# A transformer block with a routed expert layer on one core: late norms, routing groups and the shared expert are laid out anew over the engines

**Profile.** How to read it: one execution, slowest core, us unless ns; L and a number is a source line. 1 busy time by engine, 2 the same in 40 slices (tenths; PEclk the granted TensorE clock), 3 DMA queues, 4 the chain that set the end, 5 groups by cost and what they waited for, 6 DMA issues and landing times. The chain is left out here.

```text
span 1115.6 us, 18636 instructions
## 1 busy us (share of the span) xinstructions
PE 928.6 (83%) x4782; PEld 656.5 (59%) x4782; DVE 849.9 (76%) x2403; ACT 571.5 (51%) x1441; POOL 772.0 (69%) x991
## 2 busy tenths in 40 slices
PE   1678999999999999999989888999986527899970
PEld 0345766666676667666666656666654314577750
DVE  3688888888888888888989898988893566644435
ACT  2336556666566665666656664656654422233320
POOL 3577777677777677777777766788986447557770
PEclk9988999999999999999999999999997857999995
DMA  9997000000000000000000000000000001144438
GB/s 241 253 195 65 1 1 1 2 1 1 1 1 1 1 1 1 1 1 1 1 1 2 1 1 1 11 10 11 12 10 10 1 10 51 61 123 136 137 94 233
DMA packets 67345, 47.15 MB, mean 42 GB/s; under 512 B 22386, under 2 KB 58658, under 8 KB 67114
## 3 DMA queue, kind: packets, MB, share of 16 engines
q1 hardware_dynamic: 52792, 32.77, 13.6%
q0 software_dynamic: 4608, 9.51, 2.5%
q10 hardware_dynamic: 9842, 3.69, 1.4%
HBM read 24.71 MB, written 21.23 MB: 41 GB/s over the span
## 5 line engine op out<-in xcount | busy, mean ns | idle before, releaser
L1140 POOL TENSOR_TENSOR kv<-qk,v 128x1024 f32<-128x1024 f32 x128 | 252.0, 1969 | 4.7 <-DVE qk L1538 3.8
L1238 PE MATMUL ps<-kv,tri 128*128 128x384 f32 (+1 forms) x768 | 248.8, 461 | 0.0
L1544 DVE TENSOR_TENSOR prod<-ps,qk 128x1152 f32<-128x1152 f32 x128 | 173.1, 1352 | 51.7 <-PE ps L1238 51.3
L1238 PEld LDWEIGHTS ps<-kv,tri 128*128 128x128 f32 x768 | 139.8, 196 | 71.0 <-issue 5.7
L1552 DVE TENSOR_REDUCE red<-prod 128x144 f32<-128x1152 f32 x128 | 173.2, 1353 | 4.4
L1287 PE MATMUL ps<-x1T,w 128*128 128x512 f32 x256 | 135.6, 612 | 8.7 <-ACT hT L1413 5.2
L1276 PE MATMUL ps<-w,hT 128*128 128x128 f32 x1024 | 129.4, 281 | 6.4 <-DVE y L1589 6.4
L1276 PEld LDWEIGHTS ps<-w,hT 128*128 128x128 f32 x1024 | 123.7, 198 | 18.0 <-issue 18.0
L1384 ACT ACTIVATE rl<-ps 128x256 f32<-128x256 f32 x128 | 48.7, 380 | 135.3 <-PE ps L1226 135.1
L779 POOL DMA_INDIRECT expert_out_scratch<-kv,dest_u x80 | 76.6, 958 | 47.2 <-DVE kv L973 27.4
L1226 PE MATMUL ps<-wqkv,xT 128*128 128x384 f32 x256 | 108.9, 508 | 0.0
(11 more groups left out here) (221 smaller groups left out, 2116.5 us busy)
## 6 DMA issues: line engine op xcount, KB each, us to landing
kv<-expert_in_scratch SPq DMA_DIRECT2D x16, 330.0 KB, 3.2
expert_in_scratch<-room SPq DMA_DIRECT2D x16, 325.0 KB, 13.0
expert_out_scratch<-room SPq DMA_DIRECT2D x4, 1024.0 KB, 12.3
mod<-mod_scratch SPq DMA_DIRECT2D x1, 2304.0 KB, 8.9
x_wide<-in_L_attn_x_dram SPq DMA_DIRECT2D x8, 256.0 KB, 6.3
ewg<-in_L_ffn_w_gate_dram SPq DMA_DIRECT2D x16, 88.0 KB
expert_out_scratch<-kv,dest_u POOLq DMA_INDIRECT x80
w<-in_L_attn_W_dram SPq DMA_DIRECT2D x1, 1024.0 KB, 9.8
```

The source lines that it names most:

```text
L1140: pool.tensor_tensor(kv[:, n, 0:HD * D].rearrange("p (e h d) -> p e h d", e=HD, h=H), qk[:, n, 1, :].rearrange("p (h d) -> p h d", h=H).un ...
L1238: mm = pe.matmul(ps_cum[:, j, 0:columns], tri[:, :], kv[:, n, j * CB:j * CB + columns], start=True, stop=True)
L1544: dve.tensor_tensor(prod[:, :].rearrange("p (b e c) -> p b e c", b=3, e=3), ps_cum.rearrange("p b (e c) -> p b e c", e=3), qk[:, n, 0, :]. ...
```

**Timings so far.**

- median of 3 runs: 1119.1 us (1118.72 to 1120.69)
- profiled execution, its own time: 1117.32 us
- its span in the trace: 1115.6 us
- TensorE busy: 928.6 us (83%)
- VectorE busy: 849.9 us (76%)
- ScalarE busy: 571.5 us (51%)
- GpSimd busy: 772.0 us (69%)
- granted TensorE clock, mean: 0.946

**Computes.**

```python
x                                    # 8 rows x 512 tokens x 128 features, float32
mod = silu(c) @ wmod                 # per row: sa, ca, ga, sb, cb, gb
h = ln(x) * (1 + ca) + sa
for l in range(4):                   # 16 heads of 8, FF 512
    h = h + causal_linear_attention(h) @ Wo[l] + bo[l];  h = ln(h)
    h = ln(h + gelu(h @ W1[l] + b1[l]) @ W2[l] + b2[l])
x = x + ga * ln_f(h)                 # "f" norm
h = ln(x) * (1 + cb) + sb            # "g" norm
p = softmax(h @ router_w + router_b) # 16 experts, top 2, capacity 640 each
x = x + gb * (h + shared_mlp(h) + routed_experts(h, p))
```

**Change tried.** The scaling product of the f and g norms of rows 0 to 2 (and of f of row 3) stays on VectorE; the add behind it goes to GpSimd, a step later. The late rows' norms leave ScalarE out: VectorE subtracts the mean and multiplies by the scale into PSUM (centre), and, when GpSimd has the root, multiplies by it and adds (finish). Rows 0 to 2 form one routing group in place of two, and logits are read from PSUM by VectorE without a copy; 24 scatters of these rows keep to the loop, at other quarters, and GpSimd's tail begins with eight of row 3. The shared expert's rows 0 and 1 are put between the last rows' routing; its residual is added by a third product with the identity on TensorE, ScalarE copies the sum out, and VectorE scales and adds it during the experts.

```diff
...
-        F_STATS = {(19, 1): (0,), (21, 1): (1,), (23, 1): (2,), (31, 1): (3,), (32, 2): (4,), (33, 0): (5,), (34, 0): (6,)}
-        F_ROOT = {(19, 3): (0,), (21, 3): (1,), (23, 3): (2,), (31, 2): (3,), (33, 0): (4, 5), (34, 0): (6,)}
-        F_NORM = {(20, 0): (0,), (22, 0): (1,), (24, 0): (2,), (31, 3): (3,), (33, 0): (4,), (33, 2): (5,), (34, 0): (6,)}
-        F_APPLY = {(20, 1): (0,), (22, 1): (1,), (24, 1): (2,), (31, 3): (3,), (33, 0): (4,), (33, 2): (5,), (34, 2): (6,)}
-        G_STATS = {(20, 2): (0,), (22, 2): (1,), (24, 2): (2,), (32, 0): (3,), (33, 0): (4,), (33, 2): (5,), (34, 2): (6,)}
-        G_ROOT = {(20, 3): (0,), (22, 3): (1,), (24, 3): (2,), (32, 1): (3,), (33, 1): (4,), (34, 0): (5,)}
-        G_NORM = {(21, 1): (0,), (23, 1): (1,), (25, 1): (2,), (32, 1): (3,), (33, 3): (4,), (34, 0): (5,)}
-        G_APPLY = {(21, 2): (0,), (23, 2): (1,), (25, 2): (2,), (32, 2): (3,), (33, 3): (4,), (34, 2): (5,)}
-        LOOP_TURN = {(22, 0): (0,), (24, 0): (1,), (26, 0): (2,)}
-        LOOP_LOGITS = {(22, 1): (0,), (24, 1): (1,), (26, 1): (2,)}
-        DRAIN_LOGITS = {(33, 0): (3,), (34, 0): (4,)}
-        ROUTE_SHIFT = {(24, 2): (0,), (26, 2): (1,), (34, 2): (2,)}
-        ROUTE_EXP = {(25, 0): (0,), (27, 0): (1,), (34, 2): (2,)}
-        ROUTE_FIRST = {(25, 1): (0,), (27, 1): (1,), (34, 3): (2,)}
-        ROUTE_SECOND = {(25, 2): (0,), (27, 2): (1,), (34, 3): (2,)}
-        ROUTE_WEIGHTS = {(25, 3): (0,), (27, 3): (1,), (34, 3): (2,)}
-        LOOP_COUNTS = {(26, 0): (0,), (28, 0): (1,)}
-        ROUTE_PLACE = {(26, 1): (0,), (28, 1): (1,)}
-        LOOP_ROWS = len(LOOP_LOGITS)
-        LOOP_GROUPS = len(LOOP_COUNTS)
-        SCATTER_FROM = 27
+        F_STATS = {(19, 1): (0,), (20, 1): (1,), (21, 1): (2,), (31, 1): (3,)}
+        F_ROOT = {(19, 3): (0,), (20, 3): (1,), (21, 3): (2,), (31, 3): (3,)}
+        F_NORM = {(20, 0): (0,), (21, 0): (1,), (22, 0): (2,), (32, 0): (3,)}
+        F_MULT = {(20, 1): (0,), (21, 1): (1,), (22, 1): (2,), (32, 1): (3,)}
+        F_ADD = {(21, 1): (0,), (22, 1): (1,), (23, 1): (2,), (32, 2): (3,)}
+        G_STATS = {(21, 2): (0,), (22, 2): (1,), (23, 2): (2,)}
+        G_ROOT = {(21, 3): (0,), (22, 3): (1,), (23, 3): (2,)}
+        G_NORM = {(22, 0): (0,), (23, 0): (1,), (24, 0): (2,)}
+        G_MULT = {(22, 1): (0,), (23, 1): (1,), (24, 1): (2,)}
+        G_ADD = {(23, 1): (0,), (24, 1): (1,), (25, 1): (2,)}
+        LOOP_TURN = {(24, 0): (0,), (25, 0): (1,), (26, 0): (2,)}
+        LOOP_LOGITS = {(24, 1): (0,), (25, 1): (1,), (26, 1): (2,)}
+        LOOP_COUNTS = {(28, 0): (0,), (28, 1): (1,)}
+        LOOP_SCATTERS = {(28, 3): 2, (29, 1): 2, (29, 3): 2, (30, 1): 2, (30, 3): 2, (31, 1): 2, (31, 3): 2, (32, 1): 4, (32, 2): 2, (33, 1): 4}
+        LOOP_ROWS = 3
+        NORM_ROWS = 4
+        ROUTES = ((0, 3), (3, 4), (4, 6), (6, 7), (7, 8))
+        COUNTS = ((0, 2), (2, 3), (3, 4), (4, 6), (6, 7), (7, 8))
+        LOOP_PARTS = 2
...
+        def f_mult(engine, b):
+            engine.wait_ge(q["f_norm"], b + 1)
+            engine.wait_ge(q["gf_ga_ready"], 1)
+            engine.tensor_tensor(X[:, tile_rows(b), :], f_xn[:, :, :], wide(f_scale_of(b)), ALU.mult).then_inc(q["f_gain"], 1)
+        def f_add(engine, b):
+            engine.wait_ge(q["x0_shifted"], b + 1)
+            engine.wait_ge(q["f_gain"], b + 1)
+            engine.tensor_tensor(X[:, tile_rows(b), :], X[:, tile_rows(b), :], x0[:, tile_rows(b), :], ALU.add
+                                 ).then_inc(q["x2_ready"], 1)
...
-        def dve_g_apply(dve, b):
-            dve.wait_ge(q["g_norm"], b + 1)
-            dve.tensor_tensor(Hr[:, tile_rows(b), :], g_xn[:, :, :], wide(mod[:, b:b + 1, 4, :]), ALU.mult
-                              ).then_inc(q["g_scaled"], 1)
+        def g_mult(engine, b):
+            engine.wait_ge(q["g_norm"], b + 1)
+            engine.tensor_tensor(Hr[:, tile_rows(b), :], g_xn[:, :, :], wide(mod[:, b:b + 1, 4, :]), ALU.mult
+                                 ).then_inc(q["g_scaled"], 1)
...
+        def g_add(engine, b):
+            engine.wait_ge(q["g_scaled"], b + 1)
+            engine.tensor_tensor(Hr[:, tile_rows(b), :], Hr[:, tile_rows(b), :], wide(mod[:, b:b + 1, 3, :]), ALU.add
+                                 ).then_inc(q["h_ready"], 1)
...
+        def centred(b, name):
+            bank = 7 if b == B - 1 else 1 if name == "f" else 2
+            return ps[:, bank, :].rearrange("p (n d) -> p n d", n=NT)
+        def dve_f_centre(dve, b):
+            if b == B - 1:
+                dve.wait_ge(y2_done, TILES * L)
+            dve.wait_ge(q["f_mv"], (b + 1) * NT)
+            for n in range(NT):
+                ins = dve.scalar_tensor_tensor(out=centred(b, "f")[:, n, :], in0=X[:, b * NT + n, :], scalar=f_mean_var[:, b % 2, n, 0:1],
+                                               in1=mod[:, b, 2, :], op0=ALU.subtract, op1=ALU.mult)
+            ins.then_inc(q["f_gain"], 1)
+        def dve_f_finish(dve, b):
+            dve.wait_ge(q["f_rstd"], b + 1)
+            dve.wait_ge(q["f_gain"], b + 1)
+            dve.wait_ge(q["x0_shifted"], b + 1)
+            for n in range(NT):
+                ins = dve.scalar_tensor_tensor(out=X[:, b * NT + n, :], in0=centred(b, "f")[:, n, :], scalar=f_small[:, b % 2, 2, n:n + 1],
+                                               in1=x0[:, b * NT + n, :], op0=ALU.mult, op1=ALU.add)
+            ins.then_inc(q["x2_ready"], 1)
+        def dve_g_centre(dve, b):
+            dve.wait_ge(q["g_mv"], (b + 1) * NT)
+            for n in range(NT):
+                ins = dve.scalar_tensor_tensor(out=centred(b, "g")[:, n, :], in0=X[:, b * NT + n, :], scalar=g_mean_var[:, b % 2, n, 0:1],
+                                               in1=mod[:, b, 4, :], op0=ALU.subtract, op1=ALU.mult)
+            ins.then_inc(q["g_scaled"], 1)
+        def dve_g_finish(dve, b):
+            dve.wait_ge(q["g_rstd"], b + 1)
             dve.wait_ge(q["g_scaled"], b + 1)
-            dve.tensor_tensor(Hr[:, tile_rows(b), :], Hr[:, tile_rows(b), :], wide(mod[:, b:b + 1, 3, :]), ALU.add
-                              ).then_inc(q["h_ready"], 1)
...
+            late = 2 * LOOP_ROWS * NT
+            scatter_row(late, late + 2 * NT)
             pool_g_root(pool, 6)
             pool_f_root(pool, 7)
-            scatter_row(2 * LOOP_ROWS * NT, 2 * LOOP_ROWS * NT + 3)
+            scatter_row(late + 2 * NT, late + 2 * NT + 3)
             pool_g_root(pool, 7)
-            scatter_row(2 * LOOP_ROWS * NT + 3, 2 * TILES)
+            scatter_row(late + 2 * NT + 3, 2 * TILES)
...
-            def shared(i):
-                gate_up(hT_all[:, ds(first(i) * P, S)], swg, S, i // NT)
-            def shared_down(i):
-                pe.wait_ge(q["eha_done"], i // NT + 1)
-                pe.wait_ge(q["ehb_done"], i // NT + 1)
-                wait(pe, q["ysh_done"], i)
+            def shared(r):
+                gate_up(hT_all[:, r * S:(r + 1) * S], swg, S, r)
+            def shared_down(r):
+                pe.wait_ge(q["eha_done"], r + 1)
+                pe.wait_ge(q["ehb_done"], r + 1)
+                wait(pe, q["shd_sb"], r)
                 for n in range(NT):
                     o = ps[:, 5, n * P:(n + 1) * P]
-                    pe.matmul(o, hid_a[:, n * P:(n + 1) * P], swd[:, 0, :], start=True, stop=False)
+                    pe.matmul(o, hT_all[:, (r * NT + n) * P:(r * NT + n + 1) * P], ident[:, :], start=True, stop=False)
+                    pe.matmul(o, hid_a[:, n * P:(n + 1) * P], swd[:, 0, :], start=False, stop=False)
                     mm = pe.matmul(o, hid_b[:, n * P:(n + 1) * P], swd[:, 1, :], start=False, stop=True)
-                mm.then_inc(q["shd_ps"], 4)
-            def shared_step(i):
-                shared(i)
-                shared_down(i - NT)
-            for b in (5, 6):
-                pe_turn(pe, b, ps[:, 3, :])
-                pe_logits(pe, b, ps[:, 0, 0:NT * E])
-            pe_route(pe, 2)
-            pe_route(pe, 3)
+                mm.then_inc(q["shd_ps"], 1)
+            pe_turn(pe, 6, ps[:, 3, :])
+            pe_logits(pe, 6)
+            pe_counts(pe, 3)
+            pe.wait_ge(y2_done, TILES * L)
+            shared(0)
+            pe_counts(pe, 4)
             pe_turn(pe, 7, ps[:, 3, :])
-            pe_logits(pe, 7, ps[:, 0, 0:NT * E])
-            pe_route(pe, 4)
-            shared(0)
-            shared_step(NT)
-            for i in range(2 * NT, TILES, NT):
-                shared_step(i)
-            shared_down(TILES - NT)
+            pe_logits(pe, 7)
+            shared(1)
+            shared_down(0)
+            pe_counts(pe, 5)
+            for r in range(2, B):
+                shared(r)
+                shared_down(r - 1)
+            shared_down(B - 1)
...
+            def shared_kept(r):
+                act.wait_ge(q["shd_ps"], r + 1)
+                act.activation(hT_all[:, r * S:(r + 1) * S], ps[:, 5, :], ACT.Copy).then_inc(q["shd_sb"], 1)
             act_turned(act, 6, ps[:, 3, :])
```

(233 more changed lines are left out.)

154 lines of the change are left out of this document (67 added, 87 removed).

**Estimate beforehand.** TensorE limits the steady loop; the change acts where it does not, with scatters and shared expert side by side after the last residual stream. Gains of 4 (loop), 5 (drain) and 4 us sum to 13: 1106 us, range 1097 to 1115.

**After the run.** The kernel now needs 1.1% more time.

| | before | after |
|---|---|---|
| median of 4 runs each | 1119.89 us (1118.72 to 1121.03) | 1132.56 us (1131.39 to 1134.32) |
| span of the profiled execution | 1115.6 us | 1130.2 us |
| VectorE busy | 849.9 us | 847.3 us |
| GpSimd busy | 772.0 us | 769.8 us |

The ratio is 1.0108, with a 95% interval from 1.0075 to 1.0141: slower, by 12.7 us by the medians.

The account below looks back on a forecast made before the run.

Parts of the forecast that it names:

- The loop: Rows 0 to 2's final norms and routing: two VectorE adds per early row move to GpSimd, one routing group; 4 us gained.
- The drain: TensorE's 5.68 us wait for a VectorE residual behind a late norm: norms without ScalarE and reordering win 5 us.
- The scatters: After the last residual stream: row 3's eight scatters start up to 15 us sooner, so scatters should stop binding.
- The eight scatters that hold up the roots: GpSimd's tail: row 3's scatters delay its roots for rows 6 and 7; counted within the net 4 us.
- The net of 4 us: Stretch after the last residual stream: 11 us from woven rows, less 5 us residual products and the held roots.
- The sentence on how it could end slower: Near 1124 us if scatters hold the roots, last routing ends no earlier, drain wins nothing, residual products add 5 us.
- The two woven rows: Shared expert: two of eight rows done inside the routing waits, 42.9 us / 8 x 2 = 11 us gained.
- The residual product: Shared expert on TensorE: an extra product per tile, estimated at an eighth of 42.9 us, 5 us lost.

**Why the prediction was wrong.**

The forecast was 1106 us, 13 us faster; measured were 1132.56 against 1119.89 us, 12.7 us slower. The main cause is the serial chain from the last row's residual stream to the first expert transpose, which grew from 77.3 to 90.7 us (from GpSimd's last write of a row into X, the stream write, to TensorE's first transpose of an expert's rows). Three costs lie on it, each undone alone: GpSimd's row 3 scatters ahead of the norm roots of rows 6 and 7 (8.9 us), the shared expert's row 1 ahead of row 7's expert choice on VectorE and ScalarE (7.75 us), and the residual product on TensorE (7.9 us). These are readings of one trace each; by the times the three gave 6.9, 4.7 and 8.1 us, each to some 4 us. With all three undone the kernel ran at 0.9964 of the time before.

By the marks the change gained 6.4 us in the loop, lost 5.8 us of that in the drain, lost 13.4 us in the chain and 1.8 us behind it; forecast were gains of 4, 5 and 4 us.

The loop, 4 us forecast: right in kind, and low. TensorE's busy share between 560 and 700 us rose from 0.882 to 0.919, and the stream write at 807.06 us came at 800.69, 6.4 us earlier. No run undoes this part alone.

The drain, 5 us forecast from norms without ScalarE and a residual that no longer waits: right until the last step, where it fell. TensorE's wait of 5.68 us for that residual shrank to 0.77 us. The kernel led by 10.2 us and then 8.7 us at the third and second last stream writes, and by 0.6 us at the last. The forecast looked at the wait that the change removes and not at where the new order puts row 5's transposes, ahead of the last row's FFN product: TensorE waited 5.90 us there, and its two product groups took 3.76 and 3.75 us at the lower clock level (granted 0.50), for 2.03 and 2.02 us at the higher. With those transposes moved behind the FFN products the last step took 17.07 us instead of 22.65 (before: 14.55), in one trace, though both groups still took some 3.6 us.

The scatters, which were to stop binding: they did not bind, but they had not bound before either. They ended at 960.85 us instead of 966.28. In the kernel before, the first expert's rows had landed by 971.4 us, and the first transpose at 972.94 us waited for VectorE; so moving row 3's eight scatters forward could win nothing until the rest of the chain was some 2 us shorter.

The eight scatters that hold up the roots: seen, but given no figure of their own. The net of 4 us, from 11 us for the two woven rows less 5 us for the residual product, leaves them 1 or 2 us; undone alone they gave 8.9 us. This step failed by the size of a wait. The hold can be counted from rows of the kernel before, where scatters start 1.26 us apart:

```profile
964.06 0.96 POOL L758 DMA_INDIRECT expert_in_scratch<-x_wide,scat_u  x1 [0.30 <-issue]
965.32 0.96 POOL L758 DMA_INDIRECT expert_in_scratch<-x_wide,scat_u  x1 [0.30 <-issue]
```

So eight take 10 us, and the finish of row 6, everything behind it in VectorE's order and TensorE's last counts (the product that gives the last routing group's tokens their slots) wait nearly as long. The sentence on how it could end slower named this wait, at 1124 us. The Trainium skill's "PSUM — Partial Sum Buffer", in the section "Engine vs sequencer instructions", says that the queues of ScalarE, VectorE and GpSimd are strict FIFO; the traces agree, with 7.85 us of an idle VectorE behind scatters that its work did not need.

The two woven rows, 11 us forecast: this is the step that missed by most, as nothing of it came. The price was that of two rows of work taken from the end; what was left out is that the weaving puts the second row's hidden product, which needs TensorE's down product of the first, ahead of row 7's choice on VectorE. The choice started at 940.57 us although its exponentials were ready at 937.08, and those had themselves been put behind the woven row's gates on ScalarE: with the choice ahead it started at 932.28. TensorE's wait for it, 4.71 us, also cost the higher clock on the row behind. With the weaving taken back the stretch was 89.8 us, with it 90.7. With all three costs undone the shared expert's last product ended 66.1 us behind the stream write, for 76.5 us before, and the last counts came 34.0 us behind it in both: that is close to the 11 us of the forecast, so the price of two rows was about right where nothing waits for them, though no run takes the weaving alone out of that kernel.

The residual product, 5 us forecast as an eighth of 42.9 us: mis-sized, 7.9 us measured. A row's period went from 4.72 to 5.61 us, and without the product the last counts came 0.5 us sooner as well. From the first expert transpose to the end, too, the kernels without the product were shorter: 142.7 us in the kernel before, 142.0 us with the product alone undone and 143.2 us with all three undone, against 144.4 to 145.7 us in the change and the variants that have it. Why is open.

The sum had the signs of loop, roots and residual right. It failed in that it counted work moved into waits as free, and did not follow the one chain that sets the end through each engine's new order.

**What to carry to other kernels.**

Work put into an engine's wait is free only if what the engine waits for cannot arrive while that work runs: write down, for each engine, what stands in its program ahead of each link of the chain that ends last, and price that (here eight scatters of 1.26 us and one row of the shared expert). Here three such costs on one chain added up: undone singly they gave 8.9, 7.75 and 7.9 us, and together the shared expert ended 23.9 us earlier. So undo them one at a time and then together: where the joint gain falls short of the sum, the next limit shows, here the scatters, for which TensorE then waited 6.56 us, so that the chain itself was only 18.0 us shorter.

**What the hardware showed that was not expected.**

The same stretch of the program ran at different granted clocks from one execution and variant to the next. Between 840 and 862 us, ahead of everything that the experiments changed, it was 0.77 in the profiles of the change, of the kernel with row 7's choice moved and of the one with all three costs undone, and 0.58 to 0.62 in the four other variants. The second last stream write went with it: 872.4 to 872.5 us in the first three, 874.6 to 876.2 us in the four. What sets the clock there is not shown. Stages were therefore compared from a mark inside each trace, and not by clock readings against another trace.

A short wait of TensorE in front of the shared expert went with a slower row behind it. In the five profiles in which TensorE waited 4.1 to 4.7 us for the last choice, the first product behind the counts took 1.82 to 2.06 us; in the two in which it did not wait, 1.10 us. In the change the granted clock of that row was 0.50 (944.2 to 949.7 us), and 1.00 with the choice moved (939.3 to 944.7 us).
